# A Mamba, quantized FFN, attention and expert block on one core: chunk 1's step sizes, five Silu groups and the order around them

### What does this kernel compute?

```python
def attn(x):                                  # layer 0, first half; b=2, L=512, D_IN=1024, N=16
    x, gate = split(layernorm(h) @ W_in.T)
    x = silu(conv4(x) + conv_b)
    ts, Bm, Cm = split(x @ W_x.T)             # 32, 16, 16 columns
    ts, Bm, Cm = rms(ts), rms(Bm), rms(Cm)
    dt = softplus(ts @ W_dt.T + b_dt)         # the step sizes
    A = -exp(A_log)
    for t in range(L):
        state = state * exp(dt[t] * A) + dt[t] * x[t] * Bm[t]
        y[t] = einsum('bdn,bn->bd', state, Cm[t])
    return ((y + x * D) * silu(gate)) @ W_out.T

x = x + layernorm(attn(layernorm(x)))
# layer 0, second half: 4-bit weights, inter = silu(h @ Wg) * (h @ Wu), 1376 wide, out = inter @ Wd
x = x + layernorm(ffn(layernorm(x)))
# layer 1: attention within a token, then a dense expert of 1024 and a low-rank routed one
```

### What does the change do?

Chunk 1's product for the step sizes gets a bank of the ring, its Exp and Ln run on ScalarE ahead of the scan, and its sum, its product with u and its memset move from VectorE (behind pair 2) to GpSimd (ahead of the first `times_b`). The mean square of sequence 0 moves to a fixed bank, and the first gate's second half goes behind both step size products. The small identity products fall from 12, 3, 3, 3, 8 to 7, 2, 2, 2, 6. The Silu groups, before at pairs 7, 16, 31, 41, 63 and 71, stand at 8, 19, 41 (both halves of u, one table load fewer before and behind), 63 and 71. GpSimd multiplies by C in two pairs of chunk 10 instead of three. Its four additions to x come one per pair (87 to 90) instead of two at 87 and two at 89. In the feed-forward part `unpack(2)` and `scaled(2)` come earlier, and `ffn_low(0, 0)` comes ahead of `unpack(3)`.

```diff
-POOL_MORE = (0, 1, DC + 2)
+POOL_MORE = (0, 1)
+POOL_LESS = (DC + 2,)
+SILU_AT = (QP, 2 * QP + 3, 5 * QP + 1, 7 * QP + 7, 8 * QP + 7)
-    return q in POOL_C[0 if c in POOL_MORE else c % 2]
+    return q in POOL_C[0 if c in POOL_MORE else 1 if c in POOL_LESS else c % 2]
...
-    items += [("ms", 0), ("gate", 0, 0), ("dt", 0)] + [("spread", k) for k in range(1, KH)]
+    items += [("dt", 0), ("dt", 1), ("gate", 0, 0)] + [("spread", k) for k in range(1, KH)]
...
-            keep_clock(12)
+            keep_clock(7)
             for t in range(NT):
                 turn("ssm", 0, t, xn)
-                keep_clock(3 if t < NT - 1 else 8)
+                keep_clock(2 if t < NT - 1 else 6)
...
             gate_half(0, 0, 0)
-            gate_half(0, 0, 1)
             pe.wait_ge(bias_ready, 2)
             pe.wait_ge(ld_ssmw, 16 * (1 + DC))
             dt_part(0)
-            dt_second()
+            dt_part(1)
+            gate_half(0, 0, 1)
...
-                if i == 2:
-                    second_steps()          # VectorE: sum, times u, memset
...
+            unpack(2)
             low_weights(1)
-            unpack(2)
+            scaled(2)
             for i in range(IC):
...
                 ffn_times(0, i)
                 if i == 0:
-                    scaled(2)
+                    ffn_low(0, i)
                 if i + 3 < IC:
                     unpack(i + 3)
-                ffn_low(0, i)
+                if i:
+                    ffn_low(0, i)
...
             d_matrix(0)
-            keep_gate(0, 0)
             sp_abs(0)
             sp_exp(0)
             sp_log(0)
-            act.wait_ge(dt1_ready, 1)
-            link(act.activation(dt1_log[:], psum[:, KH - 1, :], ACT.Abs))
-            act.activation(dt1_pos[:], psum[:, KH - 1, :], ACT.Relu).then_inc(dt1_taken, 1)
+            wait_work(act, ("dt", 1))
+            link(act.activation(dt1_log[:], bank(("dt", 1)), ACT.Abs))
+            act.activation(dt1_pos[:], bank(("dt", 1)), ACT.Relu).then_inc(taken_sem(("dt", 1)), 1)
+            keep_gate(0, 0)
+            link(act.activation(dt1_log[:], dt1_log[:], ACT.Exp, scale=-1.0))
+            act.activation(dt1_log[:], dt1_log[:], ACT.Ln, bias=1.0).then_inc(sp_ready, 1)
...
-                if i == 2:
-                    link(act.activation(dt1_log[:], dt1_log[:], ACT.Exp, scale=-1.0))
-                    act.activation(dt1_log[:], dt1_log[:], ACT.Ln, bias=1.0).then_inc(sp_ready, 1)
...
-                if i == 7:
+                if i == SILU_AT[0]:
                     silu_gates(0, 0)
-                if i == 2 * QP:
+                if i == SILU_AT[1]:
                     silu_gates(0, 1)
-                if i == pair_of(("cv", 1, 3)) + 5:
+                if i == SILU_AT[2]:
                     silu_u(0)
-                if i == pair_of(("cv", 1, 7)) + 5:
                     silu_u(1)
...
+            pool.wait_ge(sp_ready, 2)
+            wait_taken(pool, ("dt", 1))
+            pool.tensor_tensor(dt1_log[:], dt1_log[:], dt1_pos[:], ALU.add).then_inc(dt1_sum, 1)
+            pool.wait_ge(dt1_sum, 1)
+            pool.tensor_tensor(du1[:], dt1_log[:], u0[:, 1, :], ALU.mult).then_inc(dut_ready, 1)
+            pool.wait_ge(dut_ready, 1)
+            pool.memset(dt1_log[:, 0:1], BIG).then_inc(dut_ready, 1)
             for i in range(1, DBS):
                 times_b(i)
...
-                if i in (pair_of(("out", 0, NT - 1)) + 9, pair_of(("out", 0, NT - 1)) + 11):
-                    first = i - pair_of(("out", 0, NT - 1)) - 9
-                    for t in range(first, first + 2):
-                        pool.wait_ge(on_ready, t + 1)
-                        pool.tensor_tensor(x[:, t, :], x[:, t, :], obuf[0][:, t, :], ALU.add).then_inc(out_done, 1)
+                t = i - pair_of(("out", 0, NT - 1)) - 9
+                if 0 <= t < NT:
+                    pool.wait_ge(on_ready, t + 1)
+                    pool.tensor_tensor(x[:, t, :], x[:, t, :], obuf[0][:, t, :], ALU.add).then_inc(out_done, 1)
```

More of the change, by code:

```diff
@@ L259, in build @@
         dt1_pos = at("dt1_pos", 195, [L])
+        du1 = at("du1", 197, [L])
         obuf = [at("obuf0", 195, [NT, H]), at("obuf1", 141, [NT, H])]
@@ L391, in build @@
         first_dbu = sem("first_dbu")
-        dt1_ready = sem("dt1_ready")
-        dt1_taken = sem("dt1_taken")
+        ms_ready = sem("ms_ready")
         dt1_sum = sem("dt1_sum")
@@ L542, in store_rep @@
                 sp_.wait_ge(dut_ready, 2 * cc - 1)
-                sp_.dma_start(rep_dram[1, cc], du_t[:]).then_inc(rep_stored, 16)
+                sp_.dma_start(rep_dram[1, cc], (du1 if cc == 1 else du_t)[:]).then_inc(rep_stored, 16)
                 sp_.wait_ge(dut_ready, 2 * cc)
-                sp_.dma_start(rep_dram[0, cc], dt_t[:]).then_inc(rep_stored, 16)
+                sp_.dma_start(rep_dram[0, cc], (dt1_log if cc == 1 else dt_t)[:]).then_inc(rep_stored, 16)
                 sp_.wait_ge(rep_stored, 32 * cc)
@@ L707, in ms_part @@
             def ms_part(b):
-                item = ("ms", b)
-                start(item)
                 pe.wait_ge(sq_ready, b + 1)
-                product(item, [(meanmat[0:2 * R, :], sq[0:2 * R, :])], rows=2 * R).then_inc(work_ready, 1)
+                if b == 0:
+                    pe.matmul(psum[0:2 * R, 1, :], meanmat[0:2 * R, :], sq[0:2 * R, :], start=True, stop=True)\
+                        .then_inc(ms_ready, 1)
+                else:
+                    item = ("ms", 1)
+                    start(item)
+                    product(item, [(meanmat[0:2 * R, :], sq[0:2 * R, :])], rows=2 * R).then_inc(work_ready, 1)
             def dt_part(cc):
@@ L819, in spread_du @@
                 spread_one(du_t, k, bank(item)).then_inc(work_ready, 1)
-            def dt_second():
-                pe.matmul(psum[:, KH - 1, :], wdt[0:2 * R + 1, P:2 * P], ssmn[0:2 * R + 1, :], start=True, stop=True)\
-                    .then_inc(dt1_ready, 1)
             def gate_half(b, c, h):
@@ L859, in _ @@
                 spread_du(k)
-            pe.wait_ge(dt1_taken, 1)
             spread_dt_half(1)
@@ L1170, in normed_ssm @@
             def normed_ssm(b):
-                item = ("ms", b)
                 dve.wait_ge(rr_ready, b + 1)
[L1174 to L1177, removed]
+                root = bank(("ms", 1)) if b else psum[:, 1, :]
+                dve.tensor_tensor(ssmn[0:64, :], ssm[0:64, :], root[0:64, :], ALU.mult).then_inc(ssmn_ready, 1)
+                if b:
+                    dve.wait_ge(ssmn_ready, 2)
+                    dve.nop().then_inc(taken_sem(("ms", 1)), 1)
             def unpack(i):
@@ L1296, in _ @@
                               bc[:, 0, :].unsqueeze(1).broadcast_to([P, 2, L]), ALU.mult).then_inc(first_dbu, 1)
[L1298 to L1307, removed]
             dve.wait_ge(z_stored, 64)
@@ L1701, in inv_rms @@
             def inv_rms(b):
[L1703 to L1706, removed]
+                if b:
+                    wait_work(act, ("ms", 1))
+                    mean = bank(("ms", 1))[0:64, :]
+                else:
+                    act.wait_ge(ms_ready, 1)
+                    mean = psum[0:64, 1, :]
+                link(act.activation(rr[0:64, :], mean, ACT.Ln, bias=epst[0:64, 1:2]))
+                act.activation(mean, rr[0:64, :], ACT.Exp, scale=-0.5).then_inc(rr_ready, 1)
             def sp_abs(cc):
@@ L1967, in _ @@
                     inv_rms(1)
-                if i == 7:
+                if i == SILU_AT[0]:
                     silu_gates(0, 0)
-                if i == 2 * QP:
+                if i == SILU_AT[1]:
                     silu_gates(0, 1)
-                if i == pair_of(("cv", 1, 3)) + 5:
+                if i == SILU_AT[2]:
                     silu_u(0)
-                if i == pair_of(("cv", 1, 7)) + 5:
                     silu_u(1)
-                if i == pair_of(("gate", 1, 3)) + 9:
+                if i == SILU_AT[3]:
                     silu_gates(1, 0)
-                if i == pair_of(("gate", 1, 7)) + 7:
+                if i == SILU_AT[4]:
                     silu_gates(1, 1)
-                if i in (7, 2 * QP, pair_of(("cv", 1, 3)) + 5, pair_of(("cv", 1, 7)) + 5,
-                         pair_of(("gate", 1, 3)) + 9, pair_of(("gate", 1, 7)) + 7):
+                if i in SILU_AT:
                     act.preload_act_table_set(LOG_EXP)
```

### Where does the old version spend its time?

The page is one execution under the profiler, slowest core; times in us unless marked ns, Lnnn a source line. Parts: engine busy times, 40 slices in busy tenths (PEclk is TensorE's granted clock), DMA queues, the critical chain, the costliest instruction groups (busy, mean ns, idle before and its releaser), DMA issues. The chain is left out here.

```text
span 828.8 us, 8406 instructions
## 1 busy us (share of the span) xinstructions
PE 688.4 (83%) x2790; PEld 327.1 (39%) x2790; DVE 691.8 (83%) x696; ACT 463.1 (56%) x778; POOL 491.7 (59%) x257
## 2 busy tenths in 40 slices
PE   8969759998767788556646869999999999999993
PEld 7623213333212222111112223444444546787882
DVE  6789889989999999998999998998274565595668
ACT  4565786797655775866654543766325346323421
POOL 2419999989999999999999940110002014340151
PEclk9998979999958998857757979999999999999998
DMA  8333122330543514630235219962030030000011
GB/s 271 74 109 122 66 103 91 128 127 25 203 131 126 192 63 165 203 127 28 100 127 177 77 29 246 258 172 75 1 152 1 1 102 1 1 1 1 1 51 51
DMA packets 42001, 82.39 MB, mean 99 GB/s; under 512 B 6743, under 2 KB 10240, under 8 KB 41704
## 3 DMA queue, kind: packets, MB, share of 16 engines
q1 hardware_dynamic: 41960, 81.87, 31.0%
HBM read 70.65 MB, written 11.21 MB: 99 GB/s over the span
## 5 line engine op out<-in xcount | busy, mean ns | idle before, releaser
L2205 POOL TENSOR_TENSOR dbu<-rep_du,bc 128x1024 f32<-128x1024 f32 x127 | 297.4, 2366 | 22.6 <-ACT rep_du L1882 19.4
L1748 ACT ACTIVATE psum<-rep_dt,aneg 128x512 f32<-128x512 f32 x256 | 166.2, 682 | 123.7 <-DVE hc L1151 101.0
L1140 DVE TENSOR_TENSOR_SCAN psum<-psum,dbu 128x1024 f32<-128x1024 f32 x87 | 198.8, 2285 | 8.0 <-ACT psum L1748 6.4
L914 PE MATMUL psum<-hc,stk 128*32 128x512 f32 x512 | 84.5, 737 | 58.4 <-POOL hc L2214 34.3
L1151 DVE TENSOR_TENSOR hc<-psum,bc 128x1024 f32<-128x1024 f32 x87 | 106.5, 1224 | 3.4 <-PE psum L914 0.4
L2214 POOL TENSOR_TENSOR hc<-hc,bc 128x1024 f32<-128x1024 f32 x41 | 96.5, 2353 | 8.8 <-DVE hc L1140 8.3
L1140 DVE TENSOR_TENSOR_SCAN hc<-psum,dbu 128x1024 f32<-128x1024 f32 x41 | 93.5, 2281 | 7.4 <-PE psum L914 2.8
L673 PE MATMUL psum<-xf_hi,gu_hi 128*128 128x512 f16 x176 | 66.8, 379 | 1.0 <-ACT sg L2040 1.0
L673 PE MATMUL psum<-xf_lo,gu_hi 128*128 128x512 f16 x176 | 66.7, 379 | 0.0
L673 PE MATMUL psum<-xf_hi,gu_lo 128*128 128x512 f16 x176 | 66.7, 379 | 0.0
L673 PE MATMUL psum<-xT,w_g 128*128 128x512 f32 x120 | 60.1, 648 | 6.9 <-ACT rep_du L1882 5.0
(11 more groups left out here) (267 smaller groups left out, 1453.6 us busy)
## 6 DMA issues: line engine op xcount, KB each, us to landing
rep_dt<-rep_scratch SPq DMA_DIRECT2D x60, 256.0 KB, 3.4
rep_du<-rep_scratch SPq DMA_DIRECT2D x60, 256.0 KB, 4.3
cw<-c_scratch SPq DMA_DIRECT2D x11, 768.0 KB, 7.6
qw<-qgu_in SPq DMA_DIRECT2D x11, 512.0 KB, 4.7
bc<-bc_scratch SPq DMA_DIRECT2D x16, 256.0 KB, 4.6
rep_scratch<-du_t SPq DMA_DIRECT2D x15, 256.0 KB, 2.0
rep_scratch<-dt_t SPq DMA_DIRECT2D x15, 256.0 KB, 2.3
qw<-qd_in SPq DMA_DIRECT2D x11, 256.0 KB, 5.4
```

The costliest lines, as they stand in the source:

```text
L914: last = pe.matmul(y_rows(k), stk[:], hc[:, (i + k // 2) % HCS, k % 2, :], start=False, stop=(s == GN - 1))
L1140: dve.tensor_tensor_scan(h, a, dbu[:, i % DBS].rearrange("p e t -> p (e t)"), 0.0, ALU.mult, ALU.add)\
L1748: last = act.activation(psum[:, 2 * (i % 2) + e, :], rep_dt[:, cc % 2, k, :], ACT.Exp, scale=aneg[:, k, c, n:n + 1])
L2205: pool.tensor_tensor(dbu[:, i % DBS], rep_du[:, cc % 2, k:k + 2, :], bc[:, n, :].unsqueeze(1).broadcast_to([P, 2, L]), ALU.mult).then_inc( ...
```

### How long did it take before?

| | before |
|---|---|
| median of 3 runs | 831.49 us (831.03 to 831.93) |
| the profiled execution's own time | 831.04 us |
| its span | 828.8 us |
| TensorE (PE) busy | 688.4 us, 83% |
| VectorE (DVE) busy | 691.8 us, 83% |
| ScalarE (ACT) busy | 463.1 us, 56% |
| GpSimd (POOL) busy | 491.7 us, 59% |
| mean granted TensorE clock | 0.909 |

### What was predicted before the run?

VectorE was taken to pace the scan until GpSimd limits it, TensorE to limit behind the scan. Gains of 1.7 + 4.5 + 1 + 1.2 + 1.8 = 10.2 us gave 821.3 us; predicted 821.5 us, between 818.0 and 826.5.

### Did it help?

The edit hardly moved the run time (-0.4%).

| | before | after |
|---|---|---|
| median of 5 runs | 831.49 us (831.03 to 831.93) | 828.54 us (827.10 to 829.16) |
| ratio to before, 95% interval | | 0.996 (0.9945 to 0.9974) |
| the profiled execution's own time | 831.04 us | 827.18 us |
| its span | 828.8 us | 825.4 us |
| TensorE / VectorE busy | 688.4 / 691.8 us | 686.3 / 690.6 us |

The kernel is 2.95 us faster by the medians, where 10 us were forecast; the measured time lies 2.0 us above the upper end of the range. Between the two profiled executions the times differ by 3.86 us and the spans by 3.4; the other 0.4 us lie outside the span, which is 2.2 us shorter than the time before and 1.8 us after.

What follows compares the result with a forecast made beforehand.

Steps and rivals of the forecast that it cites:

- the step that VectorE and GpSimd set the pace all through the scan: Scan, 58 to 500 us: VectorE sets the pace, its savings counting only until GpSimd, 28 us busy per chunk, becomes the limit.
- the feed-forward start: Feed-forward part: VectorE gives the first low half about 2 us earlier, TensorE's 2.00 us wait goes; 1.8 us gained.
- Head and scan start: Before the scan: fewer small products, with transposes then waiting for normalized tiles, gain 1.7 us; the scan start adds 0.
- The balance of 0 for the scan start: Scan start: step sizes about 0.9 us earlier, but ScalarE's chunk 1 Exp and Ln ahead of the first decay cost as much.
- the 1.7 us for the head: Head: small products removed save 2.1 and 0.5 us, but transposes then wait for normalized tiles, so 1.7 us gained.
- Chunks 0 and 1: VectorE loses 1.59 + 2.72 us and Silu waits shrink; GpSimd's 28 us per chunk leave room for only some 4.5 us.
- Later Silu groups: Scan: Silu savings later than those counted in chunks 0 and 1 gain another 1 us.
- the merged group adds at pair 41 about what it saves at 31: Scan: merging u's Silu groups saves the wait at pair 31 but adds about as much at pair 41.
- Chunk 10: Scan, chunk 10: the 2.4 us wait for GpSimd goes, one more C product costs VectorE 1.2 us; 1.2 us gained.
- the strongest counter-case: Lower TensorE clock in the projection adds some 10 us, merged Silu group delays decays 3 us more: 834 us; slower, chance 0.03.

### Why was the prediction wrong?

The direction was right, the size was not: 10.2 us were forecast, 2.95 us measured (3.4 us between the two profiles' spans, which the terms below add up to; another 0.4 us between their times lies outside the spans and is not explained). The main cause of the shortfall is the step that VectorE and GpSimd set the pace all through the scan, so that the waits of VectorE could be counted as gains. In chunks 2 to 4 TensorE sets it, with the second sequence's projection and convolution between its sums: the changed kernel with eight more products of 0.9 us there took 7.25 us more in that stretch. The three chunks took 83.97 us before and 84.55 us after, and both times they ended 9.1 us behind TensorE's last convolution. In chunk 5, where VectorE does set the pace, the merged Silu group cost 1.57 us. These two stretches together gave back 2.15 us where the sum had a gain of 1. TensorE limits chunk 0 as well, and the feed-forward start, the next largest miss, gave little of its 1.8 us.

Term by term:

- **Head and scan start, 1.7 us forecast, 1.42 found.** Fewer small products brought the projection 1.10 us forward (14.32 to 13.22 us), which then waited 0.37 us for VectorE's low halves. The first step size was taken 1.83 us earlier (51.48 to 49.65 us), and with ScalarE's Exp and Ln of chunk 1 now ahead of the first decay, 1.42 us were left at the first scan. The balance of 0 for the scan start was 0.3 us too low, the 1.7 us for the head 0.6 us too high.
- **Chunks 0 and 1, 4.5 us forecast, 3.27 found, and 1.64 to 3.27 in the five profiles with full gate products, so the profiled execution had the best of them.** VectorE lost its 4.3 us for chunk 1's step sizes, the first Silu wait fell from 2.65 to 0.45 us, and the second's of 2.01 us left chunk 1: 8.5 us in all. New in their place are waits of 1.09 and 2.27 us in chunk 0 and 1.81 us more for one small VectorE operation behind pair 9. The forecast let GpSimd's busy time limit this gain; TensorE did. Its first sum of the scan stands behind two gate products, part of them at the lower clock: 8.56 to 10.16 us. With half of them left out the two chunks took another 2.53 us less.
- **Later Silu groups, 1 us forecast, a loss of 2.15 found in chunks 2 to 5.** The second group, moved from pair 16 to 19, now makes waits of 0.21 and 1.54 us there. Leaving pair 32 removed a wait of 1.96 us that TensorE's order hid. With the two groups of u apart again that wait was back, the three chunks took 84.03 us all the same, chunk 5 took 25.99 instead of 27.57 us, and the kernel 826.05 us. Of the 2.15 us the merged group's 1.57 are sure; the other 0.58 us, in chunks 2 to 4, are no more than profiles vary, since another profile of the same code took 83.95 us there. The prediction said that the merged group adds at pair 41 about what it saves at 31; it added 1.5 us and saved nothing.
- **Chunk 10, 1.2 us forecast, 0.98 found.** The wait of 2.36 us for GpSimd went, one more C product of 1.22 us came to VectorE, and smaller waits changed (a new one of 0.79 us for decays).
- **Feed-forward start, 1.8 us forecast, 0.9 us by the means of profiles with either order, and none in the profiled execution.** TensorE's wait of 2.00 us became two of 0.82 and 1.22 us. With the old order put back the kernel took 828.86 us instead of 828.54. The term took the longest wait for the price. Behind it stood another, of 1.27 us on VectorE for scales still under way; that their arrival is the limit there is argued and not shown.

The sum of the found terms is 1.42 + 3.27 - 2.15 + 0.98 - 0.08 = 3.44 us. The last term is the stretch from the last y product to VectorE's last addition, 332.84 us before and 332.92 after. The first half of the strongest counter-case, a drop of the clock in the projection, did not happen: ScalarE's eight first convolution steps, each behind its projection product, all came 1.10 us earlier. Its second half, that the merged group holds up the decays, did, with 1.5 us instead of 3.

What stays open: how the gain in chunk 0 splits between the moved step sizes and the first Silu group. Both are read from the trace, and no run had only one of them.

### What carries over to other kernels?

Before a wait is priced, find who sets the length of that stretch: compare windows between marks common to two traces, or add a small piece of work to one engine and see whether all of it comes through. A busy share of 91% did not show TensorE as the limit; 7.25 us of added work that came through in full did. A wait that is moved out of a stretch paced by another engine saves nothing, and it costs its full price where it lands in a stretch that the waiting engine paces (1.57 us in chunk 5). An engine's idle time inside such a stretch does not clear it either: here TensorE waited 3.13 us within the run that set the length.

### What did the runs show of the hardware?

- With less work TensorE can run its next product slower. With two convolution products of four left out, it idled 3.88 us, and a product of eight passes behind that took 6.75 us instead of 3.70, at a mean granted clock of 0.54: near the lower of the two levels, 1.2 instead of 2.4 GHz. The Trainium skill, "TensorE: Matmul & The Clock Gate", section "HAM oscillation — how this bites in real kernels", describes the same fall to half rate, there behind waits for DMA; the trace agrees. It does not happen each time: the same kernel's product behind 3.23 us of idle took 3.70 us. From one profile to the next the gate products behind an idle time of 5.4 us varied from 8.56 us (clock 0.83) to 10.16 us (clock 0.70), and a wait of VectorE with them, one for one.
- A VectorE operation on 128x4 elements took 0.43 us before (96.69 to 97.12) and 2.24 us after (92.30 to 94.54). Both times a GpSimd product was under way, and the operation ended 0.02 us behind it (97.10 and 94.52 us). In the kernel before, the sum and the product for chunk 1's step sizes (128x512) took 1.59 and 2.72 us in the scan, beside GpSimd products, where the like product for chunk 0, with GpSimd idle, took 0.69. The Trainium skill, "SBUF — State Buffer", section "SBUF: two separate sides", says that an operation of VectorE with two inputs in SBUF and a GpSimd operation that reads SBUF share a port pair as an exclusive lock, taken by whichever starts first: "the other fully blocks". The rows agree. The scan, which reads PSUM and one SBUF tile, kept its 2.29 us throughout.
